# Attention tiles of 64-row products: lower and upper row groups side by side into two banks, side work in visits over two banks

## The chip, the core and the metric

One core of a Trainium2 chip runs the whole kernel in one launch. The metric is the device time in microseconds (us). The kernel before takes 2502.66 us, the median of three runs (2500.75 to 2504.67).

## The reference

The model is one layer of three parts; only the first is changed:

```python
x = x + xattn(layernorm(x), ctx)        # x: 32 x 64 x 256, ctx: 32 x 1601 x 192
x = x + state_space(layernorm(x), ...)
x = x + mixed_experts(layernorm(x), ...)

def xattn(x, y):                        # 16 heads of 64
    q = x @ Wq;  k, v = split(y @ Wkv)
    return softmax(q k^T / 8) v @ Wproj + bproj
```

## The kernel before

Everything is float32 to the reference, but the matrix products of the attention run in float16 with each operand cut into a high and a low half (`hi = f16(v)`, `lo = f16(v - hi)`), and the products hi x hi, hi x lo and lo x hi are summed in PSUM. The keys are never formed: the weights of the keys are folded into the queries (`Q`, 192 wide for each head), and those of the output into the values, so that scores are `Q` times the context and the gathered output is probabilities times the context.

Work goes in 256 *tiles* G (NT = 16 x 16). A *pair* p is two of the 32 batch elements; its 16 tiles t = G mod 16 are 8 for each element, and a tile has 128 rows: two heads of 64 query tokens. For each tile:

- TensorE (PE), `score(G)`: `Q` times the context `yT`, 1601 keys in four banks (0 to 3) of PSUM. Of the 192 context features 128 fill the array's rows (16 products, L628), and 64 remain; the upper 64 rows of that plane hold the low halves. The first four products (L623) use only the lower or the upper 64 rows.
- VectorE (DVE), `maximum(G)` (L939, two halves of 801 and 800 keys, then L941, the negated scaled maximum `nb`); ScalarE (ACT), `exponentials(G)` (L806: one instruction over all 1601 keys, with the sum as `den`); DVE, `high(G)`: the cast of the probabilities to float16 (L948); DVE, `reciprocal(G)` (L952); GpSimd (POOL), `probs_low(G)`: their low halves (L565). ACT's `join_halves` fills in the last keys.
- SyncE (SP) transposes high and low halves through DMA into `hT` and `lT`, and loads context pieces into a ring of three `stage` tiles, which POOL's `cut` splits into halves, one piece behind each tile's `probs_low` (L530 to L553; two instructions for most pieces).
- PE, two tiles later (`BEHIND = 2`), `gather(G)`: transposed probabilities times the context `yN` into one bank, `psO`. High halves meet 384 columns (high and low context, L642), low halves 192 (L643).
- ACT `sum_low` takes the low columns, times the reciprocal, into `Olo`; DVE `normalise` (L958) adds the high ones and writes `psT`, a bank of PSUM; ACT `o_high` (L830) and DVE `o_low` (L964 and L965) cut it into halves `Oh`, which SP transposes into `OT`.

Side work for other pairs stands between tiles: for the next pair the queries (`q_half`, L594) and the folding of the key weights (`qk_group`, L604, one group of two heads a step); for the pair before, the values (`values`, L660) and the output (`project`, L671); every second pair the transposed rows. Each step fills bank 7 (`psM`) behind the tile's gather, and ACT and DVE empty it (`qk_high` and `qk_low` at L797 and L931, `r_high` and `r_low`, and so on) at the end of the same turn of their loops.

Each engine has a program of its own with semaphores between them, in the order that the text of the loop gives. DVE's turn, for G in the middle, is `maximum(G)`, `high(G)`, `reciprocal(G)`, `o_low(G-3)`, `normalise(G-2)`, side work. PE's is `score(G)`, `gather(G-2)`, side work. POOL's is `probs_low(G)`, then `cut`. The lines of DVE on which steps turn:

```python
958  dve.scalar_tensor_tensor(psT[:, 0:CTX], psO[:, 0:CTX], rden[...], Olo[:, :], ALU.mult, ALU.add)
964  dve.tensor_tensor(o[:, CTX:2 * P], psT[:, P:CTX], o[:, P:CTX], ALU.subtract)
965  dve.tensor_tensor(o[:, 2 * P:], psT[:, 0:P], o[:, 0:P], ALU.subtract).then_inc(o_kept, 1)
1030 dve.tensor_tensor(folded(1, n), unfolded(n), folded(0, n), ALU.subtract)
```

L1030 (`fold_low`) and L1026 (`wk_low`) belong to the first tiles, where weights are cut. L1030's first operand `unfolded(n)` is `Wpr`, a float32 tile in SBUF, for n under 4, and `psF`, a bank of PSUM, from 4 on; the other operand is a float16 tile in SBUF in both.

## Time and profile before

| what | value |
|---|---|
| median of 3 runs | 2502.66 us |
| the profiled execution | 2500.88 us |
| its span, first to last instruction | 2499.1 us |
| PE busy | 2384.3 us (95%) |
| POOL busy | 1784.2 us (71%) |
| DVE busy | 1734.6 us (69%) |
| ACT busy | 1201.1 us (48%) |

The span is what the trace covers; the profiled execution is the device time of that same run. Attention fills the first 1880 us or so, the state space and the experts the rest. Matrix products are pipelined and their ends are modelled, so the start of one to the start of the next says more than a duration. A row of the trace gives start, duration, engine, line, operation, output and inputs, shape and count, and in brackets the idle time ahead of it with what ended it.

### The profile page before, as it was taken

What the parts mean: (1) busy time and instruction counts of PE and PEld (TensorE: products, weight loads), DVE (VectorE), ACT (ScalarE), POOL (GpSimd) and SP (SyncE); (2) the same over time, 40 slices, a digit from 0 to 9 for tenths busy, and PEclk for the clock granted to TensorE, in tenths of its full rate; (3) what the DMA queues carried; (4) which work ended last, traced back from release to release, by engine and by line L of the source; (5) the groups of instructions that cost most, each with busy time, mean ns of one, the idle gap of its engine ahead of it and who ended that gap; (6) DMA issues with size and microseconds to landing.
All of it is one profiled execution on the core that took longest, in us unless ns stands there. A gap on an engine that the chain in (4) does not pass through costs nothing. (4 is left out here: it accounts for less than half of the span.)

```text
span 2499.1 us, 60914 instructions
## 1 busy us (share of the span) xinstructions
PE 2384.3 (95%) x24180; PEld 1492.3 (60%) x24180; DVE 1734.6 (69%) x3179; ACT 1201.1 (48%) x2510; POOL 1784.2 (71%) x1395
## 2 busy tenths in 40 slices
PE   6999999999999999999999999999998688879998
PEld 3666666666666666666666666666654322356665
DVE  7766666666666666666666666666666799966765
ACT  3444344444434444434444444444335698736765
POOL 6788787878787787878787777878850298845551
PEclk9999999999999999999999999999999899989999
DMA  9788998989998989889898989889984300048885
GB/s 218 165 176 180 178 185 178 181 174 181 177 188 172 181 180 180 182 175 186 172 187 172 185 177 179 180 178 186 182 166 90 72 1 1 1 81 141 135 136 91
DMA packets 1148188, 384.32 MB, mean 154 GB/s; under 512 B 1070272, under 2 KB 1122128, under 8 KB 1147776
## 3 DMA queue, kind: packets, MB, share of 16 engines
q1 hardware_dynamic: 1147904, 380.43, 77.2%
q8 instruction: 191, 3.13, 0.5%
q14 instruction: 93, 0.76, 0.1%
HBM read 111.86 MB, written 4.19 MB: 46 GB/s over the span
## 5 line engine op out<-in xcount | busy, mean ns | idle before, releaser
L642 PE MATMUL psum<-yN,hT 128*128 128x384 f16 x3072 | 773.4, 326 | 5.5 <-DMA lT<-pl 2.6
L643 PE MATMUL psum<-yN,lT 128*128 128x192 f16 x3072 | 752.9, 246 | 0.0
L628 PE MATMUL psum<-yT,Q 128*128 128x512 f16 (+2 forms) x4096 | 745.6, 334 | 0.0
L628 PEld LDWEIGHTS psum<-yT,Q 128*128 128x128 f16 x4096 | 377.6, 97 | 375.5 <-issue 88.5
L565 POOL TENSOR_TENSOR xT<-xT 128x1601 f16<-128x1601 f32 x128 | 413.6, 3231 | 192.4 <-DVE xT L948 159.5
L939 DVE TENSOR_REDUCE mx<-psum 128x1 f32<-128x801 f32 (+1 forms) x512 | 498.5, 987 | 65.2 <-PE psum L628 57.9
L565 POOL TENSOR_TENSOR pl<-prob,ph 128x1601 f16<-128x1601 f32 x128 | 413.7, 3232 | 177.2 <-DVE ph L948 93.9
L806 ACT ACTIVATE prob<-psum,nb 128x1601 f32<-128x1601 f32 x128 | 204.4, 1597 | 505.0 <-DVE nb L941 505.0
L806 ACT ACTIVATE xT<-psum,nb 128x1601 f32<-128x1601 f32 x128 | 204.4, 1597 | 486.9 <-DVE nb L941 486.9
L642 PEld LDWEIGHTS psum<-yN,hT 128*128 128x128 f16 x3072 | 300.3, 98 | 196.7 <-issue 5.3
L948 DVE CAST xT<-xT 128x1601 f16<-128x1601 f32 x128 | 160.0, 1250 | 220.7 <-ACT xT L806 220.7
L643 PEld LDWEIGHTS psum<-yN,lT 128*128 128x128 f16 x3072 | 300.6, 98 | 6.2
L948 DVE CAST ph<-prob 128x1601 f16<-128x1601 f32 x128 | 148.3, 1158 | 220.9 <-ACT prob L806 220.9
L2045 DVE COPY W<-psum 128x1024 f32<-128x1024 f32 (+1 forms) x128 | 141.4, 1106 | 67.8 <-PE psum L1901 67.5
L1599 ACT ACTIVATE h<-hs,dec 128x512 f32<-128x512 f32 x252 | 163.6, 714 | 26.2 <-POOL hs L1653 26.0
L1653 POOL TENSOR_SCALAR hs<-h 128x512 f32<-128x512 f32 x256 | 153.9, 613 | 29.3 <-DVE h L1553 12.0
L2010 ACT ACTIVATE W<-psum 128x1024 f32<-128x1024 f32 x128 | 131.0, 1024 | 85.5 <-PE psum L1901 85.4
L1556 DVE SCALAR_TENSOR_TENSOR h<-psum,Bb,h 128x512 f32<-128x512 f32 x252 | 170.0, 743 | 2.1 <-PE psum L1677 1.1
L546 POOL TENSOR_TENSOR yN<-stage,yN 128x768 f16<-128x768 f32 x96 | 158.1, 1646 | 7.7
L623 PE MATMUL psum<-yT,Q 64*128 64x512 f16 (+2 forms) x1024 | 132.6, 337 | 8.5 <-ACT prob L806 7.0
L958 DVE SCALAR_TENSOR_TENSOR psum<-psum,rden,Olo 128x192 f32<-128x192 f32 x256 | 109.0, 426 | 31.6 <-ACT Olo L824 4.8
L824 ACT ACTIVATE Olo<-psum,rden 128x192 f32<-128x192 f32 x256 | 107.2, 419 | 8.0 <-PE psum L646 7.8
(210 smaller groups left out, 3351.3 us busy)
## 6 DMA issues: line engine op xcount, KB each, us to landing
stage<-in_ctxN SPq DMA_DIRECT2D x96, 384.0 KB
wnat<-in_WF SPq DMA_DIRECT2D x31, 512.0 KB, 5.3
stage<-in_ctxT SPq DMA_DIRECT2D x32, 400.5 KB
stage<-in_ctxT SPq DMA_DIRECT2D x32, 400.0 KB
stage<-in_ctxT SPq DMA_DIRECT2D x32, 200.2 KB
stage<-in_ctxT SPq DMA_DIRECT2D x32, 200.0 KB
OT<-Oh SPq DMA_TRANSPOSE x256, 2.8
stage<-in_ctxR SPq DMA_DIRECT2D x64, 48.8 KB
```

The lines of the kernel that those rows point to most:

```text
L546: pool.tensor_tensor(N_[:, m:m + 4, CTX:], v, N_[:, m:m + 4, 0:CTX], ALU.subtract).then_inc(piece_cut, 1)
L565: pool.tensor_tensor(pl[G % 2][:, 0:J], prob[G % 2], ph[G % 2][:, 0:J], ALU.subtract).then_inc(lo_kept, 1)
L628: ins = pe.matmul(psS[:, lo:hi], Q[p % 2][:, q, b, tt * P:(tt + 1) * P], yT[b][:, y, lo:hi], start=False, stop=(n == 3))
L642: pe.matmul(psO[:, 0:2 * CTX], hT[G % 2][:, n, :], yN[b][:, n, :], start=(n == 0), stop=False)
L643: pe.matmul(psO[:, 0:CTX], lT[G % 2][:, n, :], yN[b][:, n, 0:CTX], start=False, stop=False)
L806: act.activation(prob[G % 2], psS, ACT.Exp, bias=nb[:, G % 2:G % 2 + 1], scale=SCALE, accum_out=den[:, G % 4:G % 4 + 1]).then_inc(expd, 1)
L939: dve.tensor_reduce(mx[:, m + n:m + n + 1], psS[:, lo:hi], AX_X, ALU.max).then_inc(maxed, 1)
L948: dve.tensor_copy(ph[G % 2][:, 0:J], prob[G % 2]).then_inc(hi_kept, 1)
L1556: dve.scalar_tensor_tensor(h2[g][:, :], psU[g], Bb[:, g, t:t + 1], h1[g][:, :], ALU.mult, ALU.add).then_inc(h2_done, 1)
L1599: act.activation(h1[g][:, :], hs[g][(t + 1) % 2][:, :], ACT.Copy, scale=dec[:, g, t:t + 1]).then_inc(h1_done, 1)
L1653: pool.tensor_scalar(hs[g][t % 2][:, :], h2[g][:, :], 100.0, -100.0, ALU.min, ALU.max).then_inc(clipped, 1)
L2045: dve.tensor_copy(mixed_out(n, 1, part), mixed_in(n, 1, part)).then_inc(kept_far, 1)
```

## The change

In the attention, every large product uses 64 rows: the lower and the upper 64 rows of the operands, each into a bank of its own, alternating. Scores are done in two halves of the keys; the second round of a half exchanges the banks, behind a semaphore `laid` that the last product of the first round sets. `gather` sums lower rows into bank 4 and upper rows into bank 5; `sum_low` now scales the first and `normalise` adds the second, and the result stands in SBUF tiles `On`. The exponential is two instructions, one for each half of the keys, and the next tile's scores wait for them one by one; the two sums are added ahead of the reciprocal. Side work goes in *visits* over banks 6 and 7: two groups or both halves at once, the first round ahead of the gather and the second behind it, five key or query visits, one for values, one for output in 16 tiles. The visit of a tile is emptied in the next turn of ACT (ahead of the exponentials) and of DVE (behind `nb`, ahead of the cast). In `qk_two` the product of low weight and low query is left out.

```diff
-        Olo = sb("Olo", [P, CTX])
+        On = [sb(f"On{i}", [P, CTX]) for i in range(2)]
-        den = sb("den", [P, 4])
+        den = sb("den", [P, 2, 4])
-        psP = bank(psum, 4, C)
-        psT = bank(psum, 5)
-        psO = bank(psum, 6)
+        psO = [bank(psum, 4, CTX), bank(psum, 5, CTX)]
         psM = bank(psum, 7)
+        psW = [bank(psum, 6), psM]
+        def visit(G):
+            p, t = divmod(G, 16)
+            if p and t == 3:
+                return "values", p - 1, 0
+            if p and t == (5 if p < NPAIR else 4):
+                return "project", p - 1, 0
+            if p % 2 == 0 and p + 2 < NPAIR and t == 12:
+                return "rows", p // 2 + 1, 0
+            if p + 1 < NPAIR:
+                tiles = (0, 2, 7, 8, 9) if p else (6, 8, 9, 10, 11)
+                if t == tiles[0]:
+                    return "q", p + 1, 0
+                if t in tiles:
+                    return "qk", p + 1, tiles.index(t) - 1
+            return "", 0, 0
+        def evicted(G):
+            return G - 1 if G <= NT else G
+            FIRST, SECOND = ((0, LOWER), (1, UPPER)), ((0, UPPER), (1, LOWER))
+            def qk_two(m, turn):
+                for c in range(2):
+                    for own, w in ((True, 0), (True, 1), (False, 0)):
+                        for i, rows in (FIRST, SECOND)[turn]:
+                            g, h2 = 2 * m + i, int((rows == UPPER) == own)
+                            ins = pe.matmul(psW[i][:, (2 * c + h2) * P:(2 * c + h2 + 1) * P], WkD[rows, w, g, h2, c * P:(c + 1) * P],
+                                            qT[rows, g, h2, :], start=(turn == c == w == 0 and own),
+                                            stop=(turn == 1 and c == 1 and not own))
+                return ins
...
+                for half in range(2):
+                    if G:
+                        pe.wait_ge(expd, 2 * (G - 1) + half + 1)
+                    even, odd = 2 * half, 2 * half + 1
+                    product(even, LOWER, 3, 1, True, False)
+                    product(odd, UPPER, 3, 1, True, False)
+                    for q, y in ((0, 0), (1, 1), (0, 2), (2, 0)):
+                        product(even, LOWER, q, y, False, False)
+                        ins = product(odd, UPPER, q, y, False, False)
+                    met.append(first_laid(ins))
+                for half in range(2):
+                    pe.wait_ge(laid, met[half])
+                    even, odd = 2 * half, 2 * half + 1
+                    for n, (q, y) in enumerate(((2, 0), (0, 0), (0, 2), (1, 1))):
+                        product(even, UPPER, q, y, False, n == 3)
+                        ins = product(odd, LOWER, q, y, False, n == 3)
+                    ins.then_inc(scored, 1)
...
                 for n in range(JT):
-                    pe.matmul(psO[:, 0:2 * CTX], hT[G % 2][:, n, :], yN[b][:, n, :], start=(n == 0), stop=False)
-                    pe.matmul(psO[:, 0:CTX], lT[G % 2][:, n, :], yN[b][:, n, 0:CTX], start=False, stop=False)
+                    for m, (x, cols) in enumerate(((h, slice(0, CTX)), (h, slice(CTX, 2 * CTX)), (l, slice(0, CTX)))):
+                        for i, rows in enumerate((LOWER, UPPER)):
+                            pe.matmul(psO[i], x[rows, n, :], yN[b][rows, n, cols], start=(n == m == 0), stop=False)
...
                 if G < NT:
                     score(G)
+                what, n, m = visit(G)
...
+                if what == "qk":
+                    if m == 0:
+                        pe.wait_ge(q_kept, 2 * n + 2)
+                    else:
+                        pe.wait_ge(qk_lo, HP * n + 2 * m)
+                    met = first_laid(qk_two(m, 0))
+                if what == "values":
+                    if n + 2 < NPAIR:
+                        pe.wait_ge(qk_lo, HP * (n + 2) + 2)
+                    met = first_laid(values(n, 0))
...
                 if BEHIND <= G < NT + BEHIND:
                     gather(G - BEHIND)
+                if what in ("q", "qk", "values", "project"):
+                    pe.wait_ge(laid, met)
+                if what == "qk":
+                    qk_two(m, 1).then_inc(qk_done, 1)
...
-                act.activation(prob[G % 2], psS, ACT.Exp, bias=nb[:, G % 2:G % 2 + 1], scale=SCALE,
-                               accum_out=den[:, G % 4:G % 4 + 1]).then_inc(expd, 1)
+                for half, keys in enumerate((slice(0, JH), slice(JH, J))):
+                    act.activation(prob[G % 2][:, keys], psS[half], ACT.Exp, bias=nb[:, G % 2:G % 2 + 1], scale=SCALE,
+                                   accum_out=den[:, half, G % 4:G % 4 + 1]).then_inc(expd, 1)
...
-                act.activation(Olo[:, :], psO[:, CTX:2 * CTX], ACT.Copy, scale=rden[:, G % 4:G % 4 + 1]).then_inc(olo_kept, 1)
+                act.activation(On[G % 2][:, :], psO[0], ACT.Copy, scale=rden[:, G % 4:G % 4 + 1]).then_inc(olo_kept, 1)
-                act.activation(Oh[G % 2][:, 0:CTX], psT[:, 0:CTX], ACT.Copy).then_inc(o_hi, 1)
+                act.activation(Oh[G % 2][:, 0:CTX], On[G % 2][:, :], ACT.Copy).then_inc(o_hi, 1)
...
             def reciprocal(G):
-                dve.wait_ge(expd, G + 1)
-                dve.reciprocal(rden[:, G % 4:G % 4 + 1], den[:, G % 4:G % 4 + 1]).then_inc(recip, 1)
+                dve.wait_ge(expd, 2 * G + 2)
+                r = rden[:, G % 4:G % 4 + 1]
+                dve.tensor_tensor(r, den[:, 0, G % 4:G % 4 + 1], den[:, 1, G % 4:G % 4 + 1], ALU.add).then_inc(recip, 1)
+                dve.wait_ge(recip, 2 * G + 1)
+                dve.reciprocal(r, r).then_inc(recip, 1)
             def normalise(G):
                 dve.wait_ge(olo_kept, G + 1)
-                if G:
-                    dve.wait_ge(o_kept, G)
-                dve.scalar_tensor_tensor(psT[:, 0:CTX], psO[:, 0:CTX], rden[:, G % 4:G % 4 + 1], Olo[:, :], ALU.mult,
+                dve.scalar_tensor_tensor(On[G % 2][:, :], psO[1], rden[:, G % 4:G % 4 + 1], On[G % 2][:, :], ALU.mult,
                                          ALU.add).then_inc(normed, 1)
             def o_low(G):
                 o = Oh[G % 2]
                 dve.wait_ge(o_hi, G + 1)
-                dve.tensor_tensor(o[:, CTX:2 * P], psT[:, P:CTX], o[:, P:CTX], ALU.subtract)
-                dve.tensor_tensor(o[:, 2 * P:], psT[:, 0:P], o[:, 0:P], ALU.subtract).then_inc(o_kept, 1)
+                dve.tensor_tensor(o[:, CTX:2 * P], On[G % 2][:, P:CTX], o[:, P:CTX], ALU.subtract)
+                dve.tensor_tensor(o[:, 2 * P:], On[G % 2][:, 0:P], o[:, 0:P], ALU.subtract).then_inc(o_kept, 1)
```

The context pieces of 64 rows (`part` 2 and 3 of `cut`) are also divided anew, into two strided blocks each, so that the rows of the lower and upper group match the four key ranges; they move the same number of values. `values`, `project` and `q_both` follow the pattern of `qk_two`.

How the rows of two engines stand now. First DVE, one turn in the middle of a pair, before: `nb`, the cast, the reciprocal, the two rows of `o_low` (output `Oh`), `normalise`, and a side step (`R`, from the values) ahead of the next maxima.

```order
L941 TENSOR_SCALAR nb<-mx 128x1
L948 CAST xT<-xT 128x1601
L952 RECIPROCAL rden<-den 128x1
L964 TENSOR_TENSOR Oh<-psum,Oh 128x64
L965 TENSOR_TENSOR Oh<-psum,Oh 128x128
L958 SCALAR_TENSOR_TENSOR psum<-psum,rden,Olo 128x192
L969 TENSOR_TENSOR R<-psum,R 128x512
L939 TENSOR_REDUCE mx<-psum 128x1 x2
```

The same turn of DVE in the change, in a tile that empties a key visit (the four rows with output `Q`).

```order
L1019 TENSOR_SCALAR nb<-mx 128x1
L1009 TENSOR_TENSOR Q<-psum,Q 128x2x2x64 x4
L1026 CAST ph<-prob 128x1601
L1031 TENSOR_TENSOR rden<-den 128x1
L1033 RECIPROCAL rden<-rden 128x1
L1043 TENSOR_TENSOR Oh<-On,Oh 128x64
L1044 TENSOR_TENSOR Oh<-On,Oh 128x128
L1037 SCALAR_TENSOR_TENSOR On<-psum,rden,On 128x192
L1017 TENSOR_REDUCE mx<-psum 128x1 x2
```

The emptying of a visit moved from the end of the turn to between `nb` and the cast, an addition stands ahead of the reciprocal, and `o_low` reads `On` where it read PSUM.

Second PE, around a key step before, with the semaphores that rows wait for: the end of a gather, the step (L604), the next scores.

```order
L645 MATMUL psum<-yN,hT 128x192
L646 MATMUL psum<-yN,lT 128x192
L604 MATMUL psum<-qT,WkD 128x128 [waits qk_lo]
L604 MATMUL psum<-qT,WkD 128x128 x7
L623 MATMUL psum<-yT,Q 128x289 [waits expd]
L623 MATMUL psum<-yT,Q 128x288
```

PE in the change, at a key visit behind another one: the end of the scores (L683), the visit's first round (L667), the start of the gather (L717).

```order
L683 MATMUL psum<-yT,Q 128x400 [waits laid]
L683 MATMUL psum<-yT,Q 128x400 x7
L667 MATMUL psum<-qT,WkD 128x128 [waits qk_lo]
L667 MATMUL psum<-qT,WkD 128x128 x11
L717 MATMUL psum<-yN,hT 128x192 [waits lo_turned0,hi_turned0,normed]
L717 MATMUL psum<-yN,hT 128x192 x3
L717 MATMUL psum<-yN,lT 128x192 x2
```

The wait for `qk_lo`, the emptied banks of the visit before, moved from behind the gather to ahead of it.

## Rows read from the trace of the kernel before

**Rows 1.** Busy time in a stretch, the casts of line L948 alone (count in brackets).
```profile
64.60:1860.60 1796.00, 304.29 (x252) 1.00 0.90 179
```

**Rows 2.** Timeline of one tile: start, us, engine, line, operation, count, idle before.
```profile
1005.43 1.60 ACT L806 ACTIVATE xT<-psum,nb 128x1601 f32<-128x1601 f32 x1 [3.90 <-DVE nb L941]
...
1007.07 0.61 PE L604 MATMUL psum<-qT,WkD 128*128 128x128 f16 x8
1007.15 1.00 DVE L948 CAST xT<-xT 128x1601 f16<-128x1601 f32 x1 [1.75 <-ACT xT L806]
...
1007.61 0.52 PE L623 MATMUL psum<-yT,Q 64*128 64x289 f16 x4
...
1008.05 2.90 PE L628 MATMUL psum<-yT,Q 128*128 128x289 f16 x16
1008.06 0.15 DVE L952 RECIPROCAL rden<-den 128x1 f32<-128x1 f32 x1
1008.13 0.20 DVE L964 TENSOR_TENSOR Oh<-psum,Oh 128x64 f16<-128x64 f32 x1
...
1008.23 3.23 POOL L565 TENSOR_TENSOR xT<-xT 128x1601 f16<-128x1601 f32 x1 [2.38 <-DVE xT L948]
1008.25 0.28 DVE L965 TENSOR_TENSOR Oh<-psum,Oh 128x128 f16<-128x128 f32 x1
1008.64 0.43 DVE L958 SCALAR_TENSOR_TENSOR psum<-psum,rden,Olo 128x192 f32<-128x192 f32 x1
...
1009.97 2.02 DVE L939 TENSOR_REDUCE mx<-psum 128x1 f32<-128x801 f32 x2
...
1010.79 0.33 PE L642 MATMUL psum<-yN,hT 128*128 128x384 f16 x1
...
1012.02 0.21 DVE L941 TENSOR_SCALAR nb<-mx 128x1 f32<-128x1 f32 x1
...
1012.27 1.60 ACT L806 ACTIVATE prob<-psum,nb 128x1601 f32<-128x1601 f32 x1 [3.84 <-DVE nb L941]
...
1013.90 0.61 PE L604 MATMUL psum<-qT,WkD 128*128 128x128 f16 x8
```

**Rows 3.** Groups of DVE by line and form: count, busy us, mean ns, idle before.
```profile
L931 DVE TENSOR_TENSOR Q<-psum,Q 128x256 f16<-128x256 f32 x256 | 95.5, 416 | 11.4 <-ACT Q L797 11.3
...
L1030 DVE TENSOR_TENSOR Wp<-yN,Wp 128x512 f16<-128x512 f32 x4 | 9.1, 2314 | 0.0
...
L1030 DVE TENSOR_TENSOR Wv<-psum,Wv 128x512 f16<-128x512 f32 x4 | 2.7, 686 | 0.7 <-ACT Wv L861 0.7
```

**Rows 4.** Timeline of the second tile, the later row of L1030 by itself.
```profile
44.92 3.59 POOL L565 TENSOR_TENSOR pl<-prob,ph 128x1601 f16<-128x1601 f32 x1 [2.23 <-DVE ph L948]
...
45.34 3.70 DVE L1030 TENSOR_TENSOR Wp<-yN,Wp 128x512 f16<-128x512 f32 x1
```

**Rows 5.** Groups of POOL by line and form: the first step of a `cut`.
```profile
L544 POOL CAST yN<-stage 128x768 f16<-128x768 f32 x96 | 80.4, 838 | 2.6 <-DMA stage<-in_ctxN 2.6
```

**Rows 6.** Timeline of the first and second tile.
```profile
32.69 0.99 DVE L948 CAST xT<-xT 128x1601 f16<-128x1601 f32 x1
...
33.66 5.52 DVE L1026 TENSOR_TENSOR WkD<-Q,WkD 128x512 f16<-128x512 f32 x3
...
33.76 3.66 POOL L565 TENSOR_TENSOR xT<-xT 128x1601 f16<-128x1601 f32 x1 [3.60 <-DVE xT L948]
...
37.36 1.28 POOL L544 CAST yN<-stage 128x768 f16<-128x768 f32 x1
...
43.77 1.00 DVE L948 CAST ph<-prob 128x1601 f16<-128x1601 f32 x1 [1.75 <-ACT prob L806]
...
43.88 0.85 PE L623 MATMUL psum<-yT,Q 64*128 64x289 f16 x4 [3.16 <-ACT prob L806]
```

**Rows 7.** Groups of ACT by line and form: 512 columns out of PSUM.
```profile
L2013 ACT ACTIVATE W<-psum 128x512 f32<-128x512 f32 x28 | 16.6, 592 | 0.0
```

**Rows 8.** Busy time of each engine in a stretch, granted clock after the brackets.
```profile
42.70:49.50 6.80, 5.62 (x18) 2.25 (x19) 5.73 (x6) 2.97 (x8) 4.58 (x2) 0.50 0.98 283
```

More of the change, by code:

```diff
@@ L283, in attention @@
         PIECES, RING = 8, 3
-        stage = [sb(f"stage{i}", [P, JH]) for i in range(RING)]
+        stage = [sb(f"stage{i}", [P, JH + 1]) for i in range(RING)]
         xT_flat = xT[:, :, :].rearrange("p k t -> p (k t)")
@@ L370, in attention @@
         recip = sem("recip")
[L371 removed]
+        hi_kept, joined, rest_cut = sem("hi_kept"), sem("joined"), sem("rest_cut")
+        laid = sem("laid")
         lo_kept = sem("lo_kept")
@@ L884, in _ @@
                     q_copy(1)
+                what, n, m = visit(evicted(G))
+                if what == "q":
+                    for half in range(2):
+                        q_copy(2 * n + half, psW[half])
+                if what == "qk":
+                    for i in range(2):
+                        qk_high(HP * n + 2 * m + i, psW[i])
+                if what == "rows":
+                    keep_rows(n)
+                if what == "values":
+                    for half in range(2):
+                        r_high(2 * n + half)
                 if G < NT:
@@ L1058, in _ @@
                         row_shifts()
-                    if G == NT - 8:
+                what, n, m = visit(evicted(G))
+                if what == "q":
+                    for half in range(2):
+                        q_low(2 * n + half, psW[half])
+                if what == "qk":
+                    for i in range(2):
+                        qk_low(HP * n + 2 * m + i, psW[i])
+                if what == "rows":
+                    rows_low(n)
+                if what == "values":
+                    for half in range(2):
+                        r_low(2 * n + half)
+                if what == "project":
+                    dve.wait_ge(projected, n + 1)
+                    dve.wait_ge(x_biased, n + 1)
+                    dve.tensor_tensor(X[:, n, :].rearrange("p (h c) -> p h c", h=2), both[:, :, 0:P],
+                                      X[:, n, :].rearrange("p (h c) -> p h c", h=2), ALU.add).then_inc(x_added, 1)
+                if G < NT:
+                    if G == NT - 7:
                         factors(ln2, slice(0, NPAIR - 1), NPAIR - 1)
```

257 lines of the change are left out of this document (116 added, 141 removed).

## The prediction

> **What bounds the kernel now.** I read the groups by line first, then one tile of 64 head-rows x 2 heads in order of time, then every row in which VectorE (DVE) meets GpSimd (POOL). Attention casts 252 tiles of probabilities in 1796.00 us [rows 1], 7.13 us a tile, and in a tile TensorE (PE) never pauses: the 8 products of a key group start at 1007.07, the scores at 1007.61 and 1008.05, the gathering of values at 1010.79 [rows 2]. Score and gather hand over without a gap, so PE is the bound. The reader should see the other loop beside it in the same rows: negated maximum `nb`, exponential, cast (1007.15 to 1008.15), POOL's low halves (1008.23, 3.23 us), DVE's two `o_low` subtractions, the normalisation, two maxima (2.02 us), `nb` again at 1012.02. That loop has room today because POOL's 3.23 us run beside DVE's work.
>
> **What the change saves on PE.** Lower and upper 64-row products go to different banks, two at a time. The kernel before has such pairs already: its 16 full score products stream 4 x 1601 columns in 2.74 us, 0.428 ns a column, and its four 64-row ones (1601 columns) take 0.44 us to the next line's start [rows 2]. Side by side they would be worth 0.34 us, one behind another 0.69; so they run side by side, and 0.10 us is the step to full products behind them. A tile's scores become 18 pairs of 400 to 401 columns, 7205 columns, 3.08 us instead of 3.18 (1007.61 to 1010.79). The step from full to half products is also gone ahead of the scores: 8 products of 128 columns are worth 0.44 us and took 0.54. Together 0.20 us a tile, 51 us over 256. Gathering streams the same 7296 columns (38 pairs of 192), so nothing. A pair of key groups takes 12 pairs of 128 columns instead of 16 products, since the smallest product (low weight by low query) is dropped: 0.22 us, 60 times, 13 us. Queries, values and output stream as many columns as before. So PE is owed some 64 us, if it stays the bound.
>
> **What DVE pays.** This is where I expect the end to move. `psT`, the normalised output in PSUM, becomes `On` in SBUF, so both `o_low` subtractions now read two SBUF operands. The kernel before has that case at its start. The subtraction L1030 of 128x512 takes 686 ns when one operand is in PSUM and 2314 ns in the mean of four when both are in SBUF [rows 3]. One such row started at 45.34, while POOL's low halves ran (44.92, 3.59 us), and took 3.70 us: it ended 0.53 us after POOL did [rows 4]. L931, which reads PSUM, takes 416 ns beside the same POOL work. The rule behind it is in the Trainium skill, "SBUF — State Buffer", section "Who interferes with whom": a VectorE instruction with two SBUF inputs and a GpSimd instruction that reads SBUF exclude each other, and the later one waits for the whole of the other. The rows agree (3.70 us against 0.69); by that rule the normalisation, which keeps one operand in PSUM, stays free, and without the rule the sum would be the PE one above, a gain.
>
> Which of the two comes first? Today the reciprocal starts at 1008.06, 0.09 us ahead of the cast's end, and POOL 0.08 us behind it [rows 2]. The change puts an addition of the two half denominators there; the reciprocal must wait for its result (0.15 us), so `o_low` comes no earlier than 1008.06 + 0.15 + 0.07 = 1008.28, behind POOL's 1008.23. It will lose by some 0.05 to 0.1 us in every tile, since POOL sits waiting for the cast.
>
> The loop, with the cast's start as zero: POOL starts at 1.08 and ends at 4.31. The first `o_low` had been issued long ago; a blocked row ends 0.14 us short of its own length after POOL (0.53 against 0.67), so with about 0.20 us at 4.37. POOL's next instruction, the first step of a `cut` (0.84 us, [rows 5]), stands ready by then. The rows at 33.66 show what follows: three DVE subtractions take 5.52 us together, and POOL's cast between the second and the third took 1.28 instead of 0.84 [rows 6]. They take turns, so the second `o_low` waits once more: cut to 5.07, `o_low` to 5.21. Normalisation (0.43, overlapping a little) to 5.58, maxima 5.52 to 7.54, `nb` from 7.57, exponential 0.25 later [rows 2]. The exponential is now two halves: on the line through 592 ns for 512 columns [rows 7] and 1597 ns for 1601, 801 columns take 0.86. Two of them and the 0.12 us to the cast's start give 9.66.
>
> So 9.66 us a tile against 7.13: 252 x 2.53 = 638 us. An old tile says the same: with two-SBUF work behind the reciprocal, casts stood at 32.69 and 43.77, 11.08 us apart [rows 6]. Below, the bound is that the second wait does not occur (0.76 us less a tile, 192 us); above, PE falls out of step (0.4 us more, 100 us).
>
> **What PE waits for, newly.** PE's first half of a visit now stands ahead of the gather. In 45 tiles (31 key visits that follow another at once, and 14 values visits behind one) it waits for DVE to empty the banks of the visit before, and DVE does this behind this tile's `nb`. On the loop's clock PE ends its scores at 2.1, and resumes at 7.78 + 4 x 0.416 = 9.44. Then a round of 6 pairs of 128 columns (0.33), the gather (3.12) and the second round (0.33) put the next scores 3.55 us into the next tile. Their first half is complete after 14 of 18 pairs (2.40) and 0.16 of drain (L628 ends at 1010.95, 0.16 behind the next start [rows 2]), at 6.1 instead of being there at 5.52: 0.6 us late. A values visit has 20 steps of 128 columns on either side of the gather, 1.1 us each, which makes that 2.1 us. 31 x 0.6 + 14 x 2.1 = 48 us. PE idles 7 us in these tiles. After an idle time of 3.16 us that ended at 43.88 [rows 6] the granted clock stood at 0.50, the 1.2 GHz level, from 42.70 to 49.50 [rows 8]; 5.6 us of that lay behind the resumption and cost 2.8 us. So between 48 and 48 + 45 x 2.8 = 174 us. In other tiles (3.5 us idle) the scores have over 3 us in hand, and a lower level stays hidden. Evictions otherwise fit under the two exponentials (1.84 us); 15 query visits of four rows of 512 columns (4 x 0.686) overrun by 0.9 us, and 15 statistics rows by 0.4: 19 us.
>
> The other edits cost nothing: strided 64-row stage pieces move the same bytes, POOL has over 2 us idle in such a tile, and the waits on `laid` find other work between (half a score, or a gather).
>
> **The sum.** 2500.9 us (profiled execution, 1.8 us under the median of three) + 638 + 48 to 174 + 19 = 3206 to 3332. The 64 us of PE do not show, as PE is no longer the bound. I take the middle, **3270 us**. With the outer bounds (-192, +100) the range is 3015 to 3430.
>
> **Rivals.**
> - *PE stays the bound, with its new waits* (9%). If `o_low` is issued ahead of POOL, POOL waits a few tenths instead (at 33.66 DVE was 0.10 us ahead, took its normal time, and POOL 3.66 [rows 6]); this decides at some 0.1 us. Then 2500.9 - 64 = 2437, and 45 waits of PE from the scores' end to the eviction (a maximum of 1.01, 0.24 to the end of `nb`, 4 x 0.416 = 1.66: 2.9 us) cost 131: 2568. Against it: the addition ahead of the reciprocal, and the steady 0.08 us of POOL.
> - *PE stays the bound and its waits are covered* (4%): 2437, **faster**. The place is the wait ahead of the gather; it decides at 64/45 = 1.4 us a wait. For it: PE's dense rows; against it: the order of DVE's rows puts maxima and `nb` first.
> - *Only the first `o_low` waits* (in the forecast's range): 3014 to 3140.
> - *The halves do not run side by side* (2%): 112 products a tile one after another, 14,500 columns x 2 x 0.428 = 12.4 us a tile, some 3850 us. Against it: the four half products in 0.44 us.
>
> **How the numbers follow.** The forecast with its bounds has 80%, and the range 3015 to 3430 is its own. Left out are the two rivals below it (9% and 4%), the serial case (2%), and 5% for what I have not seen, half of it between the rivals and the range and half above. What a measurement can tell from no change is about 0.2%, 5 us here. Faster: 5%, the second rival and a little of the first, should its waits be half as long; same 1%; slower 94%.
>
> **What would show it.** Right: `o_low` in the changed profile has rows of some 3 us, the second about 1 us, where 0.20 and 0.28 stood; POOL's `cut` row behind it is a little long; casts stand 9.7 us apart; PE idles 3 us ahead of the gather, waiting for DVE's normalisation, and 7 us in 45 tiles; its clock shows half level in places. Half products start in pairs, a tile's scores take 3.1 us. Wrong: short `o_low` rows and casts 6 to 7 us apart would mean that DVE got in ahead of POOL; long `o_low` rows with a shorter period would mean the loop has slack that I did not see; pairs that start one behind another would void the PE part.

## The result, and the profile after

The changed kernel takes 3247.97 us, the median of four runs (3238.78 to 3259.98), against 2503.66 us for the kernel before on the same chip: a ratio of 1.298 (95% interval 1.295 to 1.302). The profiled execution took 3238.78 us, 737.9 us more than that of the kernel before (2500.88 us).

The first view is the busy time of each engine, from the page of the changed kernel:

```profile
PE 2541.1 (79%) x44708; PEld 1857.0 (57%) x44708; DVE 2568.3 (79%) x3435; ACT 1282.3 (40%) x3022; POOL 1781.9 (55%) x1395
```

PE has gone from 95% to 79%, and DVE's busy time from 1734.6 to 2568.3 us: 834 us more, though DVE does hardly more work. The groups by line tell which instructions hold that time. Columns: line, engine, operation, names, shapes, count, then busy us, mean ns, idle before.

```profile
L1043 DVE TENSOR_TENSOR Oh<-On,Oh 128x64 f16<-128x64 f32 x256 | 815.2, 3184 | 1.3 <-ACT Oh L908 1.3
L1044 DVE TENSOR_TENSOR Oh<-On,Oh 128x128 f16<-128x128 f32 x256 | 200.1, 782 | 0.0
L1017 DVE TENSOR_REDUCE mx<-psum 128x1 f32<-128x800 f32 x256 | 249.9, 976 | 0.0
...
L575 POOL CAST yN<-stage 128x768 f16<-128x768 f32 x96 | 80.5, 839 | 1.4 <-DMA stage<-in_ctxN 1.4
...
L882 ACT ACTIVATE prob<-psum,nb 128x801 f32<-128x801 f32 x128 | 119.2, 931 | 717.2 <-DVE nb L1019 717.2
```

The first `o_low` row (L1043, 64 columns) takes 3184 ns where it took 0.20 us, and the second (L1044) 782 ns where it took 0.28 [rows 2]. Subtracting 64 columns cannot need 3 us: the row is a wait that the profile books as busy time. As the rows below show, it starts just behind POOL's subtraction and ends just behind its end. A mean that is sixteen times too long for the shape is how such a wait looks in a table.

Busy time of the cast L1026 alone, in the stretch from the fourth cast to the last (the count in brackets, the granted clock behind):

```profile
66.20:2587.80 2521.60, 251.68 (x252) 0.92 0.65 129
```

252 tiles in 2521.60 us are 10.01 us a tile, against 7.13 [rows 1]. One plain tile (one without a visit) in order of time, from one cast to the next (VectorE, POOL, ScalarE and the first product of the gather):

```profile
1064.15 1.00 DVE L1026 CAST xT<-xT 128x1601 f16<-128x1601 f32 x1 [1.67 <-ACT xT L882]
1065.06 0.15 DVE L1031 TENSOR_TENSOR rden<-den 128x1 f32<-128x1 f32 x1
1065.23 3.23 POOL L596 TENSOR_TENSOR xT<-xT 128x1601 f16<-128x1601 f32 x1 [3.87 <-DVE xT L1026]
1065.25 0.16 DVE L1033 RECIPROCAL rden<-rden 128x1 f32<-128x1 f32 x1
1065.33 3.20 DVE L1043 TENSOR_TENSOR Oh<-On,Oh 128x64 f16<-128x64 f32 x1
...
1068.39 0.83 POOL L575 CAST yN<-stage 128x768 f16<-128x768 f32 x1
1068.45 0.91 DVE L1044 TENSOR_TENSOR Oh<-On,Oh 128x128 f16<-128x128 f32 x1
1069.28 0.41 DVE L1037 SCALAR_TENSOR_TENSOR On<-psum,rden,On 128x192 f32<-128x192 f32 x1
1069.61 1.87 DVE L1017 TENSOR_REDUCE mx<-psum 128x1 f32<-128x801 f32 x2
1069.75 0.50 PE L717 MATMUL psum<-yN,hT 64*128 64x192 f16 x4 [2.85 <-DVE On L1037]
...
1071.52 0.21 DVE L1019 TENSOR_SCALAR nb<-mx 128x1 f32<-128x1 f32 x1
1071.77 0.93 ACT L882 ACTIVATE prob<-psum,nb 128x801 f32<-128x801 f32 x1 [6.85 <-DVE nb L1019]
...
1073.73 1.00 DVE L1026 CAST ph<-prob 128x1601 f16<-128x1601 f32 x1 [2.00 <-ACT prob L882]
```

Read it downwards. The reciprocal starts 0.02 us behind POOL's subtraction, where it used to start 0.17 us ahead of it [rows 2], because the addition of the two halves of `den` (L1031) now stands before it. `o_low` (L1043) comes 0.10 us behind POOL, and its row ends at 1068.53, 0.07 us behind POOL's end. The second `o_low` then ends 0.14 us behind POOL's next step, a cast of `cut`. Only then come the normalisation, the maxima, `nb` and the exponentials. PE waits 2.85 us for the normalisation, though this wait is on no one's path here: the casts stand 9.58 us apart because of DVE's chain.

What PE waited for, summed over the trace (us in total, times, longest):

```profile
PE psum L717 <- DVE On L1037: 341.6, 160, 5.6
PE psum L667 <- DVE Q L1009: 119.7, 31, 7.7
PE psum L732 <- DVE Q L1009: 65.2, 14, 5.0
```

The last two are the first rounds of visits that wait for the banks of the visit before.

### The profile page after: what moved, and what is told of

Its sections match the earlier page's. It is cut to its first block and busy times, and to the rows that moved or that the text cites. A ratio compares the mean times of both kernels' runs of the same rounds, so it can differ in the third digit from the quotient of the medians.

```text
span 3237.0 us, 102445 instructions
## 1 busy us (share of the span) xinstructions
PE 2541.1 (79%) x44708; PEld 1857.0 (57%) x44708; DVE 2568.3 (79%) x3435; ACT 1282.3 (40%) x3022; POOL 1781.9 (55%) x1395
## 5 line engine op out<-in xcount | busy, mean ns | idle before, releaser
L717 PE MATMUL psum<-yN,hT 64*128 64x192 f16 x12288 | 934.1, 269 | 398.3 <-DVE On L1037 341.6
L717 PEld LDWEIGHTS psum<-yN,hT 64*128 64x128 f16 x12288 | 623.4, 105 | 471.5 <-DVE On L1037 391.9
L683 PE MATMUL psum<-yT,Q 64*128 64x400 f16 (+1 forms) x9216 | 832.1, 331 | 5.6 <-ACT prob L882 4.9
L717 PE MATMUL psum<-yN,lT 64*128 64x192 f16 x6144 | 835.8, 268 | 0.0
L1043 DVE TENSOR_TENSOR Oh<-On,Oh 128x64 f16<-128x64 f32 x256 | 815.2, 3184 | 1.3 <-ACT Oh L908 1.3
L683 PEld LDWEIGHTS psum<-yT,Q 64*128 64x128 f16 x9216 | 437.6, 94 | 316.4 <-ACT prob L882 13.0
L882 ACT ACTIVATE xT<-psum,nb 128x801 f32<-128x801 f32 (+1 forms) x256 | 235.6, 926 | 746.6 <-DVE nb L1019 746.5
L882 ACT ACTIVATE prob<-psum,nb 128x801 f32<-128x801 f32 (+1 forms) x256 | 235.6, 926 | 717.2 <-DVE nb L1019 717.2
L717 PEld LDWEIGHTS psum<-yN,lT 64*128 64x128 f16 x6144 | 338.7, 105 | 4.8
L1026 DVE CAST xT<-xT 128x1601 f16<-128x1601 f32 x128 | 127.8, 999 | 190.9 <-ACT xT L882 190.9
L1026 DVE CAST ph<-prob 128x1601 f16<-128x1601 f32 x128 | 127.9, 999 | 180.5 <-ACT prob L882 180.0
L1044 DVE TENSOR_TENSOR Oh<-On,Oh 128x128 f16<-128x128 f32 x256 | 200.1, 782 | 0.0
```

The source lines that it names most:

```text
L683: return pe.matmul(psum[:, SHIFT[c // 2] + lo:SHIFT[c // 2] + hi], Q[p % 2][rows, q, b, tt * P:(tt + 1) * P], yT[b][rows, y, lo:hi], start ...
L717: pe.matmul(psO[i], x[rows, n, :], yN[b][rows, n, cols], start=(n == m == 0), stop=False)
L882: act.activation(prob[G % 2][:, keys], psS[half], ACT.Exp, bias=nb[:, G % 2:G % 2 + 1], scale=SCALE, accum_out=den[:, half, G % 4:G % 4 + ...
L1026: dve.tensor_copy(ph[G % 2][:, 0:J], prob[G % 2]).then_inc(hi_kept, 1)
L1043: dve.tensor_tensor(o[:, CTX:2 * P], On[G % 2][:, P:CTX], o[:, P:CTX], ALU.subtract)
L1044: dve.tensor_tensor(o[:, 2 * P:], On[G % 2][:, 0:P], o[:, 0:P], ALU.subtract).then_inc(o_kept, 1)
```

## The experiments

Eleven kernels. All ratios are against the kernel before, run on the same chip.

**1. `o_low` early.** In the changed kernel `o_low` moves ahead of the cast, where POOL is thought idle, and `o_high` ahead of the exponentials.

```diff
+                if BEHIND + 1 <= G < NT + BEHIND + 1:
+                    o_low(G - BEHIND - 1)
                 if G < NT:
...
                     high(G)
                     reciprocal(G)
-                if BEHIND + 1 <= G < NT + BEHIND + 1:
-                    o_low(G - BEHIND - 1)
```

> The changed kernel with o_low moved ahead of the cast (and o_high ahead of the exponentials), nothing else. Theory (the two o_low rows behind the reciprocal wait for POOL): both rows fall to some 0.2 and 0.3 us, the loop through DVE gets 3.9 us shorter and no longer sets the pace; PE does, with its 45 waits ahead of the gather left in: 2520 to 2600 us. Rival (the place of the visits' evictions, ahead of the cast, is what lengthens the loop): above 3150 us.

Measured: 2700.56 us, ratio 1.079 (1.077 to 1.081). 547 us of the 744 go, so the place of `o_low` against POOL is most of the loss. But it misses the range by 100 us, and experiment 5, in which no `o_low` row waits, shows that the last 200 us are not `o_low`'s.

**2. Visits apart.** In the changed kernel the visits get tiles that don't follow one another, and the values wait for the queries' eviction (`q_kept`) alone.

```diff
-                tiles = (0, 2, 7, 8, 9) if p else (6, 8, 9, 10, 11)
+                tiles = (0, 7, 9, 11, 13) if p else (6, 8, 9, 11, 13)
...
-                        pe.wait_ge(qk_lo, HP * (n + 2) + 2)
+                        pe.wait_ge(q_kept, 2 * (n + 2) + 2)
```

(The transposed rows move from tile 12 to 14, and the wait for `x_added` to the first key visit.)

> The changed kernel with its visits spread so that no visit follows another in the next tile (for pairs after the first), o_low left where it is. Theory: the waits of PE for the banks of the visit before go, 7.2 us of each 16 tiles; every tile takes the 9.6 us of a plain one: about 3140 us. Rival (long tiles come from the half clock and from other waits): within 30 us of 3248.

Measured: 3184.31 us, ratio 1.272 (1.269 to 1.275): 64 us less, and 44 more than the theory's 3140. The key visits' tiles, t=8 and 9, fell from 11.47 and 10.57 us to 9.58 and 9.62 in the mean (worked out from the casts, as all means by tile here), but the tile of the values, t=3, only from 13.62 to 12.90. The waits of PE say why:

```profile
PE psum L732 <- DMA OT<-Oh: 56.4, 16, 5.3
```

With the bank free, the values wait for the transposes of the pair's last output tile, 3.5 us each time. The first round ahead of the gather comes too early for them.

**3. Both edits together.**

> o_low early and visits spread together. Theory: PE is the bound again with the saving of 64 us or a little more: 2430 to 2480 us, faster than the kernel before. Rival (POOL, busy some 6.0 us of each tile, meets the cast and becomes the bound): 2500 us or more.

Measured: 2604.89 us, ratio 1.040 (1.038 to 1.042). The theory's range is missed by 125 us. The tiles t=8 and 9 took 6.02 and 6.56 us, while t=3 still took 14.43 and t=0, with the queries, 9.77. Casts took 1.55 and 1.34 us in the mean instead of the changed kernel's 1.00, as they now meet POOL's `cut`. The time lies in the rival's range, but the tile of the values alone stands 5.6 us above a plain one of 6.2 and its own 2.6 us of products, some 85 us in 15 pairs, so POOL is not the whole of it.

**4. `On` in SBUF alone, in the kernel before.** Its `psT` and `Olo` become two SBUF tiles; nothing else changes, so there is no addition ahead of the reciprocal.

```diff
-        Olo = sb("Olo", [P, CTX])
+        Olo = [sb(f"Olo{i}", [P, CTX]) for i in range(2)]
...
-                if G:
-                    dve.wait_ge(o_kept, G)
-                dve.scalar_tensor_tensor(psT[:, 0:CTX], ..., Olo[:, :], ALU.mult, ALU.add)
+                dve.scalar_tensor_tensor(Olo[G % 2][:, :], ..., Olo[G % 2][:, :], ALU.mult, ALU.add)
...
-                dve.tensor_tensor(o[:, CTX:2 * P], psT[:, P:CTX], o[:, P:CTX], ALU.subtract)
+                dve.tensor_tensor(o[:, CTX:2 * P], Olo[G % 2][:, P:CTX], o[:, P:CTX], ALU.subtract)
```

> The kernel before with one edit of the change alone: the normalised output stands in two SBUF tiles, so o_low reads two SBUF operands. Theory: the first o_low row starts 0.1 us ahead of POOL and keeps its 0.20 us, the second starts behind POOL and takes some 3.2 us; a tile then takes 8.9 us without a side step and 9.7 with one, in all about 3050 us. Rival (where the output stands does not matter): within 15 us of 2504.

Measured: 2627.63 us (two runs), ratio 1.049 (1.046 to 1.053). Slower, but far less than expected. Three tiles of its timeline tell why:

```profile
1001.75 0.20 DVE L963 TENSOR_TENSOR Oh<-Olo,Oh 128x64 f16<-128x64 f32 x1
1001.88 0.28 DVE L964 TENSOR_TENSOR Oh<-Olo,Oh 128x128 f16<-128x128 f32 x1
1001.90 3.34 POOL L564 TENSOR_TENSOR xT<-xT 128x1601 f16<-128x1601 f32 x1 [0.99 <-POOL yT L538]
...
1015.77 3.40 POOL L564 TENSOR_TENSOR xT<-xT 128x1601 f16<-128x1601 f32 x1 [0.93 <-DVE xT L949]
1015.80 0.28 DVE L964 TENSOR_TENSOR Oh<-Olo,Oh 128x128 f16<-128x128 f32 x1
...
1104.96 0.20 DVE L963 TENSOR_TENSOR Oh<-Olo,Oh 128x64 f16<-128x64 f32 x1
1105.05 3.22 POOL L564 TENSOR_TENSOR xT<-xT 128x1601 f16<-128x1601 f32 x1 [0.93 <-DVE xT L949]
1105.08 3.33 DVE L964 TENSOR_TENSOR Oh<-Olo,Oh 128x128 f16<-128x128 f32 x1
```

In the first the second `o_low` starts 0.02 us ahead of POOL, takes its 0.28 us, and POOL's row is 0.1 us longer instead; in the third it starts 0.03 us behind, and takes 3.33. The second tile lies between: `o_low` stands 0.03 us behind POOL in the profile and still takes 0.28 us, and POOL's row is 0.18 us longer. That is so in 114 tiles, and it is why the expectation (behind POOL, so it waits) failed. Over the trace the second row was over 0.5 us 45 times, each time 0.03 to 0.05 us behind POOL (of the first rows 16, most of 0.68 us). 45 waits of 3.05 us are 137 us, about the 124 us that the kernel lost. So two inputs in SBUF make the wait possible, and the race decides whether it comes; that they are necessary for these rows, experiment 5 shows.

**5. In place in PSUM.** The changed kernel with the normalised output written back into `psO[1]`, so that `o_low` reads PSUM again; `o_high` and `o_low` follow at once, and the next gather waits for `o_kept`.

```diff
-                    pe.wait_ge(normed, G)
+                    pe.wait_ge(o_kept, G)
...
-                dve.scalar_tensor_tensor(On[G % 2][:, :], psO[1], ...
+                dve.scalar_tensor_tensor(psO[1], psO[1], ...
...
                     normalise(G - BEHIND)
+                    o_low(G - BEHIND)
```

> The changed kernel with one part undone in another way: the normalised output is written back in place into the PSUM bank psO[1], and both its halves are taken at once behind the normalisation, so that o_low has a PSUM and an SBUF input as before; the next gather waits for o_kept where it waited for normed. Theory (o_low waits because both its inputs lie in SBUF while POOL subtracts): the two o_low rows fall from 3.18 and 0.78 us to 0.20 and 0.28, plain tiles go from 9.6 to 6.2 to 6.7 us, the visits' stalls (some 4 us at the tile of the values, 3 to 4 at two key tiles and the queries) stay: 2620 to 2720 us. Rival (the waits of PE for its banks bound the tile by themselves): plain tiles stay over 8 us, 2900 or more. Rival (the gather now waits for o_low, 1.5 us a tile): some 3000.

Measured: 2702.95 us, ratio 1.080 (1.077 to 1.082), inside the theory's range. The two `o_low` rows took 225 and 281 ns. Their place in the order was 0.9 us behind POOL's start in most tiles, so here it is the operand and not the order that sets them free.

**6. `o_low` first.** In the changed kernel `o_low` goes directly behind the cast, ahead of the addition and the reciprocal.

```diff
                     high(G)
+                if BEHIND + 1 <= G < NT + BEHIND + 1:
+                    o_low(G - BEHIND - 1)
+                if G < NT:
                     reciprocal(G)
-                if BEHIND + 1 <= G < NT + BEHIND + 1:
-                    o_low(G - BEHIND - 1)
```

> The changed kernel with o_low directly behind the cast, ahead of the addition of den and of the reciprocal; nothing else. Theory (a race: o_low starts 0.04 to 0.10 us behind POOL's subtraction, which the addition and the reciprocal, some 0.3 us together, put there): both o_low rows now start ahead of POOL, and take 0.20 and 0.28 us in most tiles; 2620 to 2740 us. Rival (two SBUF inputs wait for POOL whoever starts first): 3250, as the changed kernel. Between them (the second alone loses): some 3100.

Measured: 3139.12 us, ratio 1.254 (1.252 to 1.256). The time misses the theory's range by 400 us and comes nearest to the case between ("the second alone loses"); the groups of DVE say otherwise:

```profile
L1031 DVE TENSOR_TENSOR rden<-den 128x1 f32<-128x1 f32 x256 | 803.9, 3140 | 0.0
...
L1044 DVE TENSOR_TENSOR Oh<-On,Oh 128x128 f16<-128x128 f32 x256 | 72.9, 285 | 0.0
L1043 DVE TENSOR_TENSOR Oh<-On,Oh 128x64 f16<-128x64 f32 x256 | 55.8, 218 | 1.3 <-ACT Oh L908 1.3
```

Both `o_low` rows are short, as the theory had it. What it had overlooked is that the addition of `den` also has two inputs in SBUF. It is now the one that starts behind POOL, and one number in each partition takes 3140 ns:

```profile
1010.40 0.22 DVE L1043 TENSOR_TENSOR Oh<-On,Oh 128x64 f16<-128x64 f32 x1
1010.54 0.28 DVE L1044 TENSOR_TENSOR Oh<-On,Oh 128x128 f16<-128x128 f32 x1
1010.62 3.29 POOL L596 TENSOR_TENSOR xT<-xT 128x1601 f16<-128x1601 f32 x1 [8.82 <-issue]
1010.74 3.19 DVE L1031 TENSOR_TENSOR rden<-den 128x1 f32<-128x1 f32 x1
1013.96 0.16 DVE L1033 RECIPROCAL rden<-rden 128x1 f32<-128x1 f32 x1
```

The wait has changed its place and kept its length. The time of the run alone would have refuted a theory that holds.

**7. `On` in SBUF and an addition, in the kernel before.** Experiment 4 with a small addition ahead of each reciprocal; its sum goes to a tile that nothing reads.

```diff
+                dve.tensor_tensor(twice[:, :], den[:, G % 4:G % 4 + 1], den[:, G % 4:G % 4 + 1], ALU.add).then_inc(recip, 1)
+                dve.wait_ge(recip, 2 * G + 1)
                 dve.reciprocal(rden[:, G % 4:G % 4 + 1], den[:, G % 4:G % 4 + 1]).then_inc(recip, 1)
```

> The kernel before with the normalised output in SBUF (as in the run that did this alone, 2627.63 us, in which the first o_low row started 0.09 to 0.15 us ahead of POOL and only 45 second rows waited) and also with one small addition ahead of each reciprocal, as the changed kernel has it; the sum goes to a tile that nothing reads. Theory (the addition loses the race): the first o_low row starts behind POOL and waits some 3.2 us in nearly every tile, 2950 to 3080 us. Rival (the addition costs its own 0.15 us only): 2630 to 2670.

Measured: 3204.43 us, ratio 1.279 (1.277 to 1.282). An addition of 0.15 us costs 577 us. It comes out above the range because the second row waits as well, for `cut`:

```profile
L966 DVE TENSOR_TENSOR Oh<-Olo,Oh 128x64 f16<-128x64 f32 x256 | 815.1, 3184 | 0.9 <-ACT Oh L832 0.9
L967 DVE TENSOR_TENSOR Oh<-Olo,Oh 128x128 f16<-128x128 f32 x256 | 199.5, 779 | 0.0
```

These are the rows of the changed kernel to the nanosecond or a few (3184 and 782). So two edits together, `On` in SBUF and the addition, bring the old kernel to nearly the new one's time, with no product in pairs and no new visit in it. The Trainium skill, "SBUF — State Buffer", section "Who interferes with whom", says that issue order and not the shape of the operation decides who blocks. Experiments 4 and 7 agree: the same first row takes 0.20 us ahead of POOL and 3.2 some 0.04 to 0.1 us behind it. The order is that of issue and not quite that of the starts in the profile, as the 114 tiles of experiment 4 show.

**8. `o_low` first, and the addition with one input and a scalar.** Experiment 6, with one line more:

```diff
-                dve.tensor_tensor(r, den[:, 0, G % 4:G % 4 + 1], den[:, 1, G % 4:G % 4 + 1], ALU.add).then_inc(recip, 1)
+                dve.tensor_scalar(r, den[:, 0, G % 4:G % 4 + 1], den[:, 1, G % 4:G % 4 + 1], None, ALU.add).then_inc(recip, 1)
```

> The changed kernel with o_low directly behind the cast (3139.12 us: there both o_low rows took 0.22 and 0.28 us, but the 128x1 addition of den, now behind them, took 3.14), and with that addition written as one input and a scalar of each partition instead of two inputs. Theory (only an operation with two inputs in SBUF waits for POOL's subtraction; nb, with scalars, never did): the addition takes 0.15 to 0.25 us, plain tiles 6.2 to 6.7 us, 2630 to 2720 us. Rival (any operation that starts behind POOL and has a second operand in SBUF waits): 3139 as there.

Measured: 2706.71 us, ratio 1.083 (1.081 to 1.084): 432 us less than experiment 6 by one instruction of 128x1, and inside the theory's range.

```profile
L1031 DVE TENSOR_SCALAR rden<-den 128x1 f32<-128x1 f32 x256 | 51.8, 202 | 0.0
...
L1026 DVE CAST ph<-prob 128x1601 f16<-128x1601 f32 x128 | 190.1, 1485 | 180.5 <-ACT prob L882 180.1
```

The addition takes 202 ns, in the same place behind POOL's start. Now experiments 1, 5 and 8 stand within 7 us of each other (2700.56, 2702.95, 2706.71), though they take the wait away by order, by operand, and by both. Two of them keep some of it: in experiment 1 some `o_low` rows still meet `cut` (517 and 583 ns in the mean), and in experiment 8 the second row lost against POOL 15 times (3.3 us each). Experiment 5 has no long `o_low` row, and 199 us are left there. I read them as the visits':

```profile
PE psum L667 <- DVE Q L1009: 93.2, 31, 5.7
PE psum L732 <- DMA OT<-Oh: 41.8, 12, 4.6
```

In this kernel the tiles t=3, 8 and 9 take 13.44, 11.50 and 10.40 us beside plain ones of 6.2 to 7.0. Against a plain tile of 6.2 us and PE's own products in the visits (2.6 us for the values, 0.7 for two rounds of keys) that is 4.6, 4.6 and 3.5 us too much, 12.7 us for each of 15 pairs, 190 us (in experiment 5 the same tiles take 13.61, 11.24 and 10.32). In the changed kernel they stood only 4.0, 1.9 and 1.0 us above its plain ones: 104 us. DVE's wait had covered the rest, and this is most of the 100 us that experiment 1 missed. With the visits apart, 96 us of it came back in experiment 3 (against 1), and 118 to 163 in experiments 9 to 11 (against 5).

**9. In place, and the visits apart.** Experiment 5 with queries at tile 1, key visits at 7, 9, 11, 13, rows at 15, the values waiting for `q_kept`, and the transpose of the output issued one tile earlier:

```diff
-                if G > BEHIND:
-                    turn_o(G - BEHIND - 1)
+                if G >= BEHIND:
+                    turn_o(G - BEHIND)
```

> The changed kernel with the normalised output in place in PSUM, its transpose issued one tile earlier on SP's queue, and the visits apart: queries at tile 1, key visits at 7, 9, 11, 13, rows at 15 (6, 8, 10, 12, 14 in the first pair), the values waiting for q_kept. Theory (o_low's wait and PE's waits for banks are the whole loss): PE's own work is left, 6.24 us a plain tile and some 11 us of visits for 16 tiles, 6.9 us a tile: 2440 to 2530 us. Rival (POOL's cut against the cast and the half clock keep some 0.3 us a tile): 2530 to 2610.

Measured: 2557.76 us, ratio 1.022 (1.020 to 1.024). Above the theory's range and inside the rival's, whose causes are there (the half clock for 38 us, casts of 1.12 us). But the largest loss is neither's: the tile behind the values took 10.10 us, 3.5 above a plain one, some 52 us in 15 pairs. `turn_o` of a pair's first tile waits for the values to have read `OT`; issued a tile earlier it stands on SP's queue until then, and the low halves' transposes, which the gather needs, stand behind it (PE waited 51.3 us for `lT`, in 36 places).

**10. In place, in another order.** As 9, with queries at 0, values at 2, projection at 4, key visits at 6, 8, 10, 12, rows at 14.

> As the run with the output in place and the visits apart (2557.76 us), but with queries at tile 0, values at 2, projection at 4, key visits at 6, 8, 10, 12, rows at 14. In that run the transpose of a pair's first output tile, issued a tile earlier, stood on SP's queue until the values were through (one tile later), with the low halves' transpose behind it: the next tile but one took 10.1 us. Theory: this goes, PE's own work is left (99.8 us of 16 plain tiles and 12 to 13 us of visits, 7.0 to 7.1 us a tile, as much as the kernel before needs): 2480 to 2530 us. Rival (the values one tile earlier now wait for the last transpose of the pair): 2530 to 2570.

Measured: 2585.09 us, ratio 1.034 (1.032 to 1.035). The rival's cause, at 15 us above its range: the tile behind the values is mended, but that of the values takes 12.93 us, as its first round waits for the output.

```profile
1012.21 1.31 PE L732 MATMUL psum<-OT,Wv 64*64 64x128 f16 x80 [3.28 <-DMA OT<-Oh]
1016.69 1.31 PE L732 MATMUL psum<-OT,Wv 64*64 64x128 f16 x80
```

**11. The values behind the gather.** As 10, with both rounds of the values behind the gather of their tile.

```diff
+                if BEHIND <= G < NT + BEHIND:
+                    gather(G - BEHIND)
                 if what == "values":
...
                     met = first_laid(values(n, 0))
-                if BEHIND <= G < NT + BEHIND:
-                    gather(G - BEHIND)
```

> As the run with the output in place and queries at tile 0 (2585.09 us), but with both rounds of the values behind the gather of their tile (t=2) instead of one ahead of it. In that run PE stood 3.3 us ahead of the gather of that tile, until the transposes of the output had landed, and the tile took 12.93 us; the others took what PE's products and some 0.2 us a tile need. Theory: that tile falls to 9.0 to 9.5 us, 15 times: 2520 to 2545 us, still above the kernel before by the 12 us that its end is longer. Rival (the wait only moves to the next score): 2570 to 2590.

Measured: 2539.98 us, ratio 1.015 (1.013 to 1.017), inside the theory's range, though the tile of the values took 10.01 us and not 9.0 to 9.5. It is the best of the versions with products in pairs, and still no faster than the kernel before. Its casts:

```profile
67.70:1891.60 1823.90, 293.72 (x252) 1.00 0.97 178
```

7.24 us a tile against 7.13 [rows 1]: 28 us of the 39 that its profiled execution (2539.90 us, with a span of 2537.9) lies above that of the kernel before. The rest is 3 us ahead of the first of these casts and 8 behind the last.

## Why the prediction was right, and where it was not

**What decides.** The forecast was that `o_low`, with both inputs in SBUF, starts some 0.05 to 0.1 us behind POOL's low halves and waits for them, and that DVE's chain becomes the bound. The changed profile has it so in 253 of 256 tiles, by 0.04 to 0.10 us, and experiments 4 to 8 took the two conditions apart: without both inputs in SBUF these rows do not wait (5), with them and without the addition there is one only where the second row loses (4), with both it is there in the old kernel too (7), and another order moves it to the next instruction of that kind (6). It was closer than the rival's 9% and "in every tile" let it seem: 93 of the 253 rows started only 0.04 to 0.05 us behind POOL, where experiment 4 has rows that went through at up to 0.03.

**The loop.** 9.66 us a tile were forecast, and plain tiles took 9.58. With the cast's start as zero, in the tile above: POOL ends at 4.31 (4.31 was forecast), the first `o_low` at 4.38 (4.37), the second at 5.21 (5.21). Two sizes behind them were off, in opposite directions: the maxima took 1.87 us where 2.02 was used and began 0.06 us earlier, and an exponential half took 0.93 where the line through two shapes had given 0.86. That POOL's cast behind the first `o_low` would be a little long did not come true (839 ns against 838 [rows 5]); DVE waited, and POOL did not.

**The waits of PE.** 45 were counted, and the profile has 31 and 14. Their forecast sum of 48 to 174 us holds what they cost, 104 us (4.0, 1.9 and 1.0 us in the mean in the tiles t=3, 8 and 9 above 9.58, some 15 times each). The two parts of the term, the late bank and the clock, can be told apart, as the granted clock stayed at the 2.4 GHz level behind some of these waits. There a key visit's tile took 9.93 us, 0.35 above a plain one where 0.6 was forecast. Behind the others it stood at the 1.2 GHz level for 2.6 us or more, and the tiles took 11.2 to 12.0. For a visit of the values:

```profile
1031.45 1.94 PE L732 MATMUL psum<-OT,Wv 64*64 64x128 f16 x80 [4.70 <-DVE Q L1009]
...
1037.53 1.31 PE L732 MATMUL psum<-OT,Wv 64*64 64x128 f16 x80
1038.77 3.23 PE L683 MATMUL psum<-yT,Q 64*128 64x401 f16 x36
```

From the end of the wait to the next scores are 7.32 us. The granted clock was at half for 3.41 of them, from 0.5 us behind the wait on: the first 80 products took 1.87 us to the next line's start, the second 80 took 1.24. At the higher level two such rounds and the gather's 3.12 would be 5.6 us, 1.7 less. This tile took 13.44 us, 3.9 more than a plain one; without the 1.7 there are 2.2 left, against the forecast's "2.1 us late". So the late bank was sized about rightly, and the clock cost the rest, some 60 of the 104 us by these figures, inside its 0 to 2.8 us a wait.

The step that failed here is the idle time, "PE idles 7 us in these tiles": from the second pair on it was 4.6 to 5.0 us ahead of the values and of the key visit at t=8, and 2.9 ahead of that at t=9. PE's scores ended 4.3 and 8.1 us behind the cast and not at 2.1, since a gather at half level or an earlier visit stood ahead of them. One wait the prediction did not name, that of the values for the transposes of the output: it costs nothing while the bank comes later, and 3.3 us a pair once the bank is free (experiment 2).

**The clock.** Forecast as part of that term, half level showed in plain tiles as well. Busy times in two stretches of the gather (the granted clock behind the brackets):

```profile
1069.70:1072.50 2.80, 2.75 (x36) 2.65 (x38) 2.00 (x3) 0.73 (x1) 1.24 (x1) 0.50 0.53 84
1060.10:1063.30 3.20, 3.13 (x76) 3.12 (x78) 2.35 (x5) 1.11 (x3) 1.26 (x1) 1.00 0.68 78
```

The first gather, behind 2.85 us of idle PE, began at the 1.2 GHz level and ran 36 products in the time in which the second, behind 1.93 us, ran some 67 at 2.4 GHz. Both tiles were 9.6 us long (9.58 and 9.63): the slower gather was hidden behind DVE's chain, as forecast for such tiles.

**The sum.** 638 us were forecast for the loop; 252 plain tiles at 9.58 us against 7.13 would be 618. The visits' waits come to 104, the evictions to some 10 (19 forecast), and the tiles t=4 and 12, where POOL's first step of `cut` is shorter (0.50 us), give back 17: 715. The casts say 252 x (10.01 - 7.13) = 726; 10 of the other 11 are in the tiles of the first pair, where visits stand elsewhere (its tile t=9 took 12.15 us). Another 12 us the prediction did not have: the first of these casts stands 1.6 us later, and the end is 10.8 us longer. There the last values and the last projection now come whole behind the last gather, 160 and 96 products, and the first product of the next part (L1311) starts 37.6 us behind the last cast, where L1230 of the kernel before started 25.1 us behind its own. That the longer end is due to the visits alone was not tried.

**PE's part**, 64 us owed, does not show, as forecast. That the half products run side by side does: 36 of them (L683) keep 3.22 us, and the next line starts 3.06 to 3.09 us behind their start, against 3.18 for the old scores [rows 2].

What stays open is the last 1.5% of experiment 11. Its casts still meet POOL's `cut` (1.17 us in the mean), but those of the kernel before do so too (1.21 [rows 1]), so that is no difference between them. Idle time of PE is one: 67 us between the fourth cast and the last, where the kernel before has 7. Over the whole trace PE waits 26 us there for the transposes of the low halves, 11 for `o_low` and 10 for the transposes of the output. The queries' and the projection's tiles take 9.21 and 8.63 us. What it would gain without these waits was not tried.

## What to carry to other kernels

Before an intermediate moves from PSUM to SBUF, list every VectorE instruction that then has two SBUF inputs, however small, and look in the trace for the GpSimd work that starts within some tenths of a microsecond of it: a 128x1 addition cost 3.1 us a tile here, and writing it with a scalar operand gave 432 us back. An experiment that moves such an instruction must be read by its rows, as the wait may only pass to its neighbour. And a stall that a longer one covers does not show in the time: what the visits added to their tiles grew from 104 to 190 us once `o_low` was mended.

## What the runs showed of the hardware that was not expected

- **Some hundredths of a microsecond decide 3 us, and the first row in the profile need not win.** In experiment 4 the second `o_low` row took 0.28 us when it started 0.02 us ahead of POOL's subtraction, and 3.3 in all 22 rows that started 0.035 us or more behind. At 0.024 to 0.034 us behind, 114 rows took 0.28 us, with POOL's row at 3.40 us instead of 3.22, and 23 waited.
- **A cast with one input waits too.** In experiment 8 casts took 1.49 and 1.39 us in the mean instead of 1.00, and in the kernel before 1.21 [rows 1]. This is how a long one looks:

```profile
1036.48 1.72 POOL L570 TENSOR_TENSOR yT<-stage,yT 64x800 f16<-64x800 f32 x1
1037.02 2.04 DVE L1026 CAST ph<-prob 128x1601 f16<-128x1601 f32 x1 [2.00 <-ACT prob L882]
```

The cast starts 0.54 us into POOL's subtraction and ends 0.86 us behind it: it waited. Maxima, reciprocals, the addition with a scalar and rows with one input in PSUM did not. The Trainium skill, "SBUF — State Buffer", section "Who interferes with whom", counts casts in a two-port mode among those that contend with GpSimd; these rows agree. In the changed kernel, with its tiles of 9.6 us, no cast meets POOL's `cut`; in the versions with tiles of 7.1 to 7.9 us the casts grew by 0.12 to 0.49 us in the mean, not in the order of their speed.
